# Last sampling heads beside the first batch's experts, and a new interleaving of the last stages, in a two-layer decoder

### Which function is being tuned?

```python
# layer 0, cross attention: 16 heads of 8, 5 sampled places per query and head
loc_x = mod(ref + off + loc, sign_lens); i0 = floor(ix); i1 = i0 + 1
sk = 0.5 * (w0 * gather(Kh, i0) + w1 * gather(Kh, i1))      # the same for sv
attn = softmax(einsum('bhqd,bhqkd->bhqk', Qh / sqrt(HD), sk))
ctx = einsum('bhqk,bhqkd->bhqd', attn, sv);  y = ctx @ Wo.T + bo

# layer 0, feed-forward: 8 routed experts (2 per token) and a shared one, F = 512
top_v, top_i = top_k(softmax(flat @ gate_W.T), 2)
routed = sum_e gates[:, e] * ((silu(flat @ w1_e) * (flat @ w3_e)) @ w2_e)
y = 0.5 * shared + 0.5 * routed

# layer 1: linear attention with rotations; cross attention over 77 rows; then
def fp4_linear(x, w): return fp4_quant_dequant(x) @ fp4_quant_dequant(w).T   # blocks of 16
y = fp4_linear(silu(fp4_linear(x, w_gate)) * fp4_linear(x, w_up), w_down)    # width 352
```

### Which lines change?

- Only heads 0 to 27 are sampled in the loop of their own. The last four stand beside the first slots of the first batch's experts (`HEADS_AT`), and from head 26 on two PSUM buffers (banks 4/5 and 6/7) take turns in place of three.
- The first batch's experts use one bank for gate (1) and one for up (2), where they had two of each; the transposed slots have bank 3.
- One numbering p of all positions (28 heads, 57 slots for each batch, 160 after) replaces the pairs of tables. `settle(0)` ends at p = 37, `settle(1)` at 77, the rotations at 92 and ready at 100.
- The tail has 127 steps in place of 77. The last projection, norm, quantising of x and feed-forward of a batch go by halves of two tiles (`HALF`), one step for each stage of a quantiser, and the halves and batches are interleaved by `TAIL_AT`. The batches have buffers of their own: the second batch's lie in the expert weights' space.
- GpSimd weighs three groups of four heads of batch 1 in settle, and single heads of batch 0 only; the weighting of single heads of batch 1 goes.

```diff
-        PREPARE, SETTLE, READY, TAIL = 10, 29, 20, 77
-        EARLY, LATE = 30, 29
+        PREPARE, SETTLE, READY = 10, 29, 20
+        CROSS, HALF, TILE_STEP = 30, (53, 90), 16
+        TAIL = 127
...
-        S_BANKS = ((4, 5), (0, 1, 2))
-        PT_BANKS = ((6,), (3, 4))
-        Y_BANKS = ((7,), (5, 6))
...
+        S_BANKS = ((4, 5), (0, 1))
+        PT_BANKS = ((6,), (2,))
+        Y_BANKS = ((7,), (3,))
+        PROJ_BANK = ((6, 5), (4, 1))
+        XT_BANK = ((7, 7), (7, 0))
+        GU_BANKS = (((4, 5), (4, 5)), ((5, 6), (0, 1)))
+        HT_BANK = ((6, 6), (7, 2))
+        DOWN_BANK = ((7, 7), (4, 3))
...
-        G_BANKS = ((1, 2), (1,))
-        U_BANKS = ((4, 5), (2,))
-        XG_BANK = (6, 3)
+        G_BANKS = ((1,), (1,))
+        U_BANKS = ((2,), (2,))
+        XG_BANK = (3, 3)
...
-        SETTLE_FIRST = (9, 9, 10, 10, 10, 15, 19, 17, 17, 18, 18, 19, 19, 20, 21, 21, 22, 24, 24, 25, 26, 26, 27, 28, 28,
-                        29, 30, 30, 31)
-        SETTLE_HALF = (25, 25, 26, 26, 31, 31)
-        SETTLE_AT = (1, 0, 1, 2, 2, 2, 5, 7, 9, 10, 11, 13, 13, 15, 17, 18, 19, 20, 21, 22, 25, 26, 26)
-        ROTATIONS = (27, 29, 31, 33, 35, 37, 39, 41, 43)
-        READY_AT = (28, 30, 32, 34, 36, 38, 40, 42, 44, 45, 46, 47, 48, 49, 50, 51, 52, 53, 54, 55)
...
+        FIRST, PAIRED = 28, 26
+        MOE = (FIRST, FIRST + SLOTS_MOE)
+        LAST = FIRST + 2 * SLOTS_MOE
+        END = LAST + 160
...
+        HEADS_AT = (28, 33, 34, 35, 36, 38)
+        SETTLE_AT = (
+            (9, 12, 12, 12, 12, 16, 19, 18, 18, 18, 18, 19, 19, 21, 21, 21, 22, 24, 24, 25, 25, 25, 26, 28, 28, 28,
+             29, 30, 37),
+            (37, 37, 39, 40, 40, 40, 42, 44, 46, 47, 47, 47, 47, 50, 54, 56, 56, 58, 60, 60, 60, 60, 60, 61, 61, 64,
+             67, 74, 77))
+        ROTATIONS_AT = (51, 55, 64, 65, 69, 77, 86, 88, 92)
+        READY_AT = (65, 68, 72, 79, 85, 87, 88, 93, 94, 94, 95, 95, 95, 96, 96, 96, 96, 98, 100, 100)
+        TAIL_AT = (
+            (92, 95, 95, 97, 97, 102, 102, 102, 102, 105, 105, 105, 108, 109, 109, 111, 115, 118, 119, 120, 123, 123,
...
+             171, 176, 176, 176, 179, 180, 183, 184, 184, 184, 184, 188, 188, 188, 149, 149, 151, 152,
...
+            (142, 142, 143, 143, 143, 145, 145, 145, 145, 146, 146, 147, 148, 150, 151, 152, 152, 153, 153, 156, 156,
...
+             248, 248, 250, 252, 258, 262, 264, 264, 264, 264, 266, 266, 266, 266, 266, 272))
+        SET_BANK = (3, 4)
...
+        def buffer_before(n):
+
+            return n - BUFFERS if n < PAIRED else n - 2
+
+        def sampled(n):
+
+            a = (4, 6, 0)[n % BUFFERS] if n < PAIRED else (4, 6)[n % 2]
+            return psum[:, a:a + 2, :].rearrange("p a (t c) -> p (a t) c", t=2)
...
@@ TensorE: the last projection by halves, and the steps of the feed-forward
+                for h in range(2):
+                    if k == HALF[h]:
+                        if b:
+                            pe.wait_ge(f_done, NT)
+                        pe.wait_ge(e_ytok, 2 * b + (h + 1 if b else 2))
+                        for t in (2 * h, 2 * h + 1):
+                            ins = mm(bank[PROJ_BANK[b][h]][:, t * D:t * D + D], yT[:, b, t * P:t * P + P], ew[:, 3 * D:4 * D])
+                        ins.then_inc(e_y, 1)
+                    elif k == HALF[h] + 14:
+                        pe.wait_ge(f_xq, 2 * b + h + 1)
...
+                for t in range(NT):
+                    at = k - HALF[t // 2] - TILE_STEP - 5 * (t % 2)
+                    if at == 0:
+                        gate_up(b, t)
+                    elif at == 12:
+                        turn_hidden(b, t)
+                    elif at == 14:
+                        down(b, t)
...
@@ TensorE: experts, heads and the order of the whole
             def experts(b, beside):
 
+                pe.wait_ge(ln_xT[b], 3)
...
-            for n in range(HEADS):
+            def head(n):
+
+                if n < HEADS:
+                    gather(n)
+
+            def others(p):
+                beside(p, head, prepare, settle, rotations, ready, tail)
+
+            for n in range(FIRST):
...
-                gather(n)
-                beside_samples(n, prepare, settle)
+                head(n)
+                others(n)
 
             pe.wait_ge(ld_moe, 48)
-            pe.wait_ge(x_vread, B * H)
...
-            experts(0, beside_first)
-            experts(1, beside_second)
-            for k in range(TAIL):
-                for j in late_steps(k):
-                    tail(0, j)
-                tail(1, k)
+            pe.wait_ge(x_kread, PAIRED - 2)
+            pe.wait_ge(x_vread, PAIRED - 2)
+            for b in range(B):
+                experts(b, lambda s: others(MOE[b] + s))
+            for p in range(LAST, END):
+                others(p)
```

More of the change, by code:

```diff
@@ L236, in program, with carve_late @@
         shares = sb("shares", [P, H * NT, NK, 2])
+        def carve_late(at, shape):
+            n = int(np.prod(shape[1:]))
+            names = [f"d{i}" for i in range(len(shape) - 1)]
+            flat = wR.rearrange("p r w -> p (r w)")[:, at:at + n]
+            return flat.rearrange(f"p ({' '.join(names)}) -> p {' '.join(names)}",
+                                  **{k: v for k, v in zip(names[1:], shape[2:])}), at + n
+        xq1, at = carve_late(0, [P, NT, D])
+        hq1, at = carve_late(at, [P, 2, FI])
+        hqT1, at = carve_late(at, [P, 2, 3, P])
+        qx1, at = carve_late(at, [P, 4, 2 * P])
+        qt1, at = carve_late(at, [P, 4, FI])
+        sg1, at = carve_late(at, [P, 2, FI])
+        hf1, at = carve_late(at, [P, 2, FI])
+        qamax1, at = carve_late(at, [P, 3, 76])
+        qx0 = xSlot.rearrange("p i t k -> p (i t k)").rearrange("p (i k) -> p i k", i=4)
+        xqs, hqs, hqTs, sgs, hfs = (xq, xq1), (hq, hq1), (hqT, hqT1), (sg, sg1), (hf, hf1)
+        quant_x, quant_h, quant_max = (qx0, qx1), (qt, qt1), (qamax, qamax1)
         placesD = nc.dram_tensor("placesD", (B, NO, S), BF16, kind="Internal").ap()
@@ L332, in late_steps @@
-        def late_steps(k):
-            return range(*(min(TAIL, EARLY + j * (TAIL - EARLY) // LATE) for j in (k, k + 1)))
+            return (4 * b + 3, 3, SET_BANK[b], tail_banks(b)[3], tail_banks(b)[3])[layer]
+        S_BANKS = ((4, 5), (0, 1))
[6 more added lines that the diff above has]
+        DOWN_BANK = ((7, 7), (4, 3))
@@ new lines, in program, with beside @@
+        ROTATIONS_AT = (51, 55, 64, 65, 69, 77, 86, 88, 92)
+        READY_AT = (65, 68, 72, 79, 85, 87, 88, 93, 94, 94, 95, 95, 95, 96, 96, 96, 96, 98, 100, 100)
+        TAIL_AT = (
[14 rows of a table added]
+        SET_BANK = (3, 4)
+        def beside(p, head, prepare, settle, rotations, ready, tail):
+            for i in range(len(HEADS_AT)):
+                if HEADS_AT[i] == p:
+                    head(FIRST + i)
+            for k in range(PREPARE):
+                if PREPARE_AT[k] == p:
+                    prepare(1, k)
+            for b in range(B):
+                for k in range(SETTLE):
+                    if SETTLE_AT[b][k] == p:
+                        settle(b, k)
+            for k in range(len(ROTATIONS_AT)):
+                if ROTATIONS_AT[k] == p:
+                    rotations(k)
+            for k in range(READY):
+                if READY_AT[k] == p:
+                    ready(k)
+            for b in range(B):
+                for k in range(TAIL):
+                    if TAIL_AT[b][k] == p:
+                        tail(b, k)
@@ L336, in by_tanh, with nothing @@
+        def nothing(*_):
+            pass
         def by_tanh(b, i):
@@ L507, in _, with next_tile @@
-            first_tiles(1)
-            next_tiles(1)
+            def next_tile(b, j):
+                if j + RW < TILES:
+                    expert_weights(b, j + RW)
+                store_slots(b, j)
+                if j % 4 == 2 and j // 4 + 2 < GROUPS:
+                    slot_rows(b, j // 4 + 2)
+            for n in range(min(HEADS, FIRST + SLOTS - 2)):
+                places_of(n)
+            sp.wait_ge(r_tiles, 1)
+            for j in range(RW):
+                expert_weights(0, j)
@@ new lines, in _ @@
+            for n in range(FIRST + SLOTS - 2, HEADS):
+                places_of(n)
+            sp.wait_ge(r_scat, 16 * 2 * NT)
+            slot_rows(0, 0)
+            slot_rows(0, 1)
+            for j in range(TILES):
+                if j == 6:
+                    sp.wait_ge(x_sampled, B * H)
+                    sp.dma_start(causal[:], d["causal"]).then_inc(ld_rot, 16)
+                    sp.dma_start(blockMask[:], d["blockMask"]).then_inc(ld_rot, 16)
+                    sp.dma_start(rowHead[:], d["rowHead"]).then_inc(ld_rot, 16)
+                    sp.dma_start(ctxRows[:], d["ctxRows"]).then_inc(ld_rot, 16)
+                    sp.dma_start(lnw[:], d["lnw"]).then_inc(ld_rot, 16)
+                    sp.dma_start(lnb[:], d["lnb"]).then_inc(ld_rot, 16)
+                next_tile(0, j)
@@ L509, in _ @@
+            sp.wait_ge(r_tiles, 2)
```

(136 more changed lines are left out.)

219 lines of the change are left out of this document (61 added, 158 removed), and 10 rows, old and new, of the table TAIL_AT.

### What does the profiler show before the change?

How to read it: one execution, slowest core, us unless ns; L and a number is a source line. 1 busy time by engine, 2 the same in 40 slices (tenths; PEclk the granted TensorE clock), 3 DMA queues, 4 the chain that set the end, 5 groups by cost and what they waited for, 6 DMA issues and landing times.

```text
span 485.9 us, 9683 instructions
## 1 busy us (share of the span) xinstructions
PE 353.2 (73%) x3875; PEld 284.1 (58%) x3875; DVE 305.6 (63%) x727; ACT 138.0 (28%) x284; POOL 94.0 (19%) x106
## 2 busy tenths in 40 slices
PE   6999797738737778879858999917766265896255
PEld 3658687638722568879457799705435144674134
DVE  5567789998875546973305235417524989385785
ACT  1210233212313034233202423404670111273121
POOL 4252102301236310500412021152010301000100
PEclk9976555556556798989979999977978575599585
DMA  8907445725218325852562676010000000000000
GB/s 236 289 2 188 130 127 170 187 89 161 63 46 324 109 71 179 307 169 77 193 230 87 199 246 217 23 44 0 1 1 0 0 1 7 16 1 1 1 1 22
DMA packets 26346, 51.22 MB, mean 105 GB/s; under 512 B 3403, under 2 KB 18092, under 8 KB 26302
## 3 DMA queue, kind: packets, MB, share of 16 engines
q1 hardware_dynamic: 25278, 48.50, 31.9%
q0 software_dynamic: 1024, 2.10, 1.3%
HBM read 44.92 MB, written 5.67 MB: 104 GB/s over the span
## 4 chain that ended last, share of the span: by engine, by line
PE 33%; DVE 24%; ACT 6%; issue 5%; POOL 4%; DMA 3%; SPq 1%; POOLq 0%; DVEq 0%; ACTq 0%
PE psum L1444 27%; PE psum L1859 2%; DMA xSlot<-xD 2%; PE psum L1874 2%; ACT shared L656 2%; POOL yGot L609 1%; DVE xn L911 1%; DVE scratch L957 1%; DVE stats L899 1%; DVE scratch L959 1%; DVE shared L950 1%; DVE hidden L1242 1%; DVE qamax L944 1%; DVE x L1258 1%; DVE shared L963 1%
## 5 line engine op out<-in xcount | busy, mean ns | idle before, releaser
L1444 PE MATMUL psum<-shared 78*128 78x32 bf16 (+2 forms) x2142 | 109.1, 207 | 46.5 <-DVE shared L1062 29.9
L1444 PEld LDWEIGHTS psum<-shared 78*128 78x128 bf16 (+1 forms) x2142 | 91.4, 118 | 54.3 <-DVE scratch L1071 25.8
L1444 PE MATMUL psum<-xgT,wR 128*128 128x128 f32 x480 | 63.9, 288 | 2.3 <-ACT xgT L656 1.6
L1242 DVE TENSOR_TENSOR hidden<-gSilu,psum 128x512 f32<-128x512 f32 x37 | 25.3, 686 | 60.2 <-PE psum L1444 58.7
L1444 PEld LDWEIGHTS psum<-xgT,wR 128*128 128x128 f32 x480 | 60.9, 205 | 3.2 <-issue 2.1
L526 POOL TENSOR_SCALAR varEps<-moments 128x4 f32<-128x4 f32 x14 | 3.6, 261 | 178.1 <-DVE moments L902 178.1
L704 ACT COPY shared<-psum 128x320 f32<-128x320 f32 x32 | 22.8, 739 | 44.8 <-DVE scratch L1071 44.5
L1444 PE MATMUL psum<-wR,hidden 128*128 128x128 f32 x240 | 32.6, 279 | 3.5 <-DVE hidden L1242 2.6
L656 ACT ACTIVATE shared<-psum 128x384 f32<-128x384 f32 (+2 forms) x68 | 24.8, 397 | 35.3 <-PE psum L1897 23.4
L760 ACT ACTIVATE gSilu<-psum 128x512 f32<-128x512 f32 x37 | 22.1, 597 | 37.4 <-PE psum L1444 32.2
L1444 PEld LDWEIGHTS psum<-wR,hidden 128*128 128x128 f32 x240 | 29.3, 192 | 5.1 <-DVE hidden L1242 3.6
(11 more groups left out here) (243 smaller groups left out, 583.0 us busy)
## 6 DMA issues: line engine op xcount, KB each, us to landing
wR<-in_wE SPq DMA_DIRECT2D x30, 768.0 KB, 4.5
shared<-placesD SPq DMA_DIRECT2D x32, 400.0 KB, 3.9
xD<-ySlot SPq DMA_DIRECT2D x2, 960.0 KB, 9.2
yD<-ySlot SPq DMA_DIRECT2D x30, 64.0 KB, 4.1
xSlot<-xD SPq DMA_DIRECT2D x6, 256.0 KB, 4.3
wS<-in_wS SPq DMA_DIRECT2D x1, 768.0 KB
x<-in_x SPq DMA_DIRECT2D x2, 256.0 KB, 3.3
out<-x SPq DMA_DIRECT2D x8, 64.0 KB, 1.6
```

Source lines behind the costliest of these rows:

```text
L1242: dve.tensor_tensor(h, gSilu[:, n % 2, :], u, ALU.mult).then_inc(m_h, 1)
L1444: return pe.matmul(o, lhsT, rhs, start=start, stop=stop)
```

### How long did it take before?

| | |
|---|---|
| median of 3 runs | 483.01 us (481.34 to 484.01) |
| profiled execution, its own time | 487.71 us |
| its span | 485.9 us |
| TensorE busy | 353.2 us (73%) |
| VectorE busy | 305.6 us (63%) |
| ScalarE busy | 138.0 us (28%) |
| GpSimd busy | 94.0 us (19%) |
| mean granted TensorE clock | 0.767 |
| HBM over the span | 104 GB/s |

### What did the forecast say?

Where the change acts, the prediction took chains between engines and VectorE's queue as the bound, not one full engine. Its terms, -11 + 2 - 9 = -18 us, gave 465 us, range 452 to 478.

### Did it help?

Run time went down by 3.5%.

The changed kernel takes 466.03 us (464.1 to 468.42) against 482.99 us before: ratio 0.9654, 95% interval 0.9601 to 0.9707. The span of the profiled execution goes from 485.9 to 464.6 us, 21.3 us less. TensorE's busy time is as it was (353.2 and 352.2 us), and so is VectorE's (305.6 and 307.3 us): what went is idle time. The profiled execution of the kernel before took 487.7 us and that of the changed kernel 466.4, so the spans lie some 4 us further apart than the medians (17.0 us), and a cut of one trace against another carries a few us of such spread.

The account below looks back on a forecast made before the run.

Parts of the forecast that it names:

- this term: End, 311.0 to 485.9 us: batch 0's feed-forward beside batch 1's softmax, halves overlapping with finer steps; 9 us saved.
- The halves: End, 311.0 to 485.9 us: halves overlap with finer steps; counted within the 9 us saved there, no size alone.
- The last heads beside the shared expert: From 119.3 to 171.3 us: last heads laid over the shared expert, 52.0 us become 41, so 11 us go.
- Single gate and up banks: First batch's expert tiles: one bank each for gate and up adds 2 us.
- The forecast of no change from the first routed tile to the last expert matmul: Tile stretches, 171.3 to 311.0 us, stay as they are, TensorE being busy 120.7 of 139.7 us.
- The slower case: VectorE's settling holds hidden products; TensorE stalls 1.7 us in 15 tiles, 25 us against 18 saved: 490 us; chance slower 0.09.

### Why the time came out as predicted, and where the sum was wrong

The prediction was 465 us and the kernel takes 466. The direction and the size are right, but every term of the sum was off, and that they made up for each other is luck.

**The main cause is the order of the two batches' steps in layer 1.** With the new order of layer 1 and the order up to the experts as it was (the old front), the kernel took 0.9765 of the time before. With all of the change but the old order of layer 1, it took 1.0006 of it, and the full change 0.9654. So the new order is worth 2.4% with the old front and 3.5% with the new one, 11 to 17 us. It acts behind the experts: from the last expert matmul to the end it is 174.0 us before and 154.0 after, with the same work (VectorE 108.9 and 110.5 us, TensorE 104.5 and 102.8 us).

Every engine goes through its steps in one fixed order, so a step of the first batch that stands ahead of one of the second delays it, needed or not. Three groups of VectorE's instructions mark where the second batch stands: the adding of its gathered expert rows (its last start), the norm inside its linear attention (its first start) and the last maximum of its softmax (the last start of the group). Before (duration ns, first and last start us):

```profile
L1258 DVE SCALAR_TENSOR_TENSOR x<-yGot,gates,x x16: 346/347/352, 256.7 to 328.3; 128x128 f32<-128x128 f32 x16
L1308 DVE TENSOR_SCALAR yTok<-psum,moments,rstd x4: 405/406/406, 384.4 to 385.4; 128x128 f32<-128x128 f32 x4
L1371 DVE TENSOR_REDUCE peak<-psum x32: 447/471/480, 313.1 to 440.9; 128x4 f32<-128x308 f32 x32
```

After:

```profile
L1299 DVE SCALAR_TENSOR_TENSOR x<-yGot,gates,x x16: 343/346/353, 243.8 to 335.2; 128x128 f32<-128x128 f32 x16
L1349 DVE TENSOR_SCALAR yTok<-psum,moments,rstd x4: 402/402/410, 363.1 to 364.0; 128x128 f32<-128x128 f32 x4
L1413 DVE TENSOR_REDUCE peak<-psum x32: 466/478/479, 310.0 to 405.0; 128x4 f32<-128x308 f32 x32
```

They cut the time from the start of the last expert matmul (311.8 us before, 310.5 after) to the end into four parts, here in us for these and three other kernels:

| kernel | to the adding | to the norm | to the last maximum | to the end |
|---|---|---|---|---|
| before | 16.5 | 56.1 | 56.5 | 45.0 |
| changed | 24.7 | 27.9 | 41.9 | 59.6 |
| all new but the old order of layer 1 | 16.6 | 55.3 | 58.7 | 47.4 |
| that, with the first batch's softmax early | 33.8 | 36.3 | 60.7 | 47.4 |
| that, with its feed-forward spread as well | 33.8 | 28.1 | 61.5 | 48.7 |

In the kernel before, the second batch's linear attention takes 56.1 us from the adding to its norm, because the first batch's softmax stands between its steps, and the quantising of the first batch's x right ahead of the norm (378.3 to 384.4 us on VectorE). The changed kernel puts nearly all of that softmax ahead of the adding, where VectorE had waited for the gathered rows: the adding comes 8.2 us later and the norm comes 28.2 us sooner behind it, 20.0 us in all. Behind the norm both still have the first batch's feed-forward to do. Before, it stands ahead of the second batch's softmax (its last addition starts at 417.4 us, the first maximum of that softmax at 422.4). After, the softmax starts at 383.4 us and the feed-forward goes on around and behind it, to 424.3 us: the last maximum comes another 14.6 us sooner, and the last part takes 14.6 us more. That the feed-forward's new place gives these 14.6 us is argued and not shown, as in the last row of the table, with the feed-forward spread over the second batch's steps, that part stayed at 61.5 us.

The prediction gave this term 9 us; behind the experts it was 20. It had one place right (feed-forward of one batch beside softmax of the other), but it did not name the steps that stood in the second batch's linear attention, and it sized the gain by VectorE's idle time beside the softmax and not by when the second batch's next step can start.

**The halves: no gain.** The prediction counted them in its 9 us, with the finer steps. With the halves joined in both batches on the same positions the kernel took 466.3 us, the same. In the last 37.5 us VectorE is busy 26.7 us before and 27.1 of 37.6 us after. The finer steps were not tried alone.

**Filling the wait for the gathered rows gives nothing by itself.** TensorE was nearly idle from 320.0 to 332.3 us before. In the kernel with the new front and the old order of layer 1 (1.0006), putting the first batch's whole softmax there left the time at 0.9995: the adding then came 17.2 us later, which ate most of the 19.0 us won up to the norm. With the first batch's feed-forward also spread evenly over later steps, the kernel took 0.9839, and behind the experts 172.0 us, a quarter of the way from 178.0 to 154.0. The changed kernel fills this wait too, and whether its gain needs that was not tried; nor was it tried which of its positions give the other three quarters.

**The last heads beside the shared expert: 11 us forecast, about 6 measured.** The prediction let the two stretches, from the end of the sampling to the first routed tile, shrink from 52 to 41 us; they shrank to 46.1 (119.5 to 165.6 us). With the old front and all else new, the last expert matmul starts 6.1 us later (316.6 against 310.5 us) and the time is 1.1% longer. The overlap works (TensorE 18.4 of 24.8 us busy from 119.5 to 144.3 us, 14.1 of 28.2 before), but the change put the load of the last head's place matrix behind five expert weight loads of 768 KB on the same queue. It took 11.8 us, from 144.3 to 156.1 us, with VectorE at 2.1 of 11.7 us; 3.7 us of VectorE's idle time there end with this load, 6.0 us with a matmul. Issued ahead of the weights the load took 3.4 us and the kernel ran in 0.9556 of the time before, against 0.9654; the first routed tile started 2.4 us earlier. The prediction never looked at the order of the DMA queue. In the Trainium skill, the page "DMA: Bandwidth & Descriptors", section on queues, rings and completion order, says that on each DMA engine descriptors are consumed in ring order. By that rule a small load behind big ones waits for them; this case's runs agree, with 11.8 us behind 3.8 MB and 3.4 us ahead of them.

**Single gate and up banks: 2 us forecast, nothing measured.** With single banks and the old front the first batch's tiles took 64.4 us, with double banks 64.7 us. No measurement stood behind the 2 us.

**A cost that the sum did not have.** The new order of layer 1 slows the second batch's experts: from the first batch's first gather to the last expert matmul it takes 75.7 us before, 79.5 with the new order and the old front, 81.4 with both, and 76.0 with the new front and the old order. The traces of all five kernels with the new order have 79.2 to 81.4 us there, those of the four others 75.7 to 76.0: it costs some 4 to 5 us, and what in it costs them was not tried. So the spans add up: 6.1 us from the front less 4.8 us (last expert matmul at 316.6 instead of 311.8 us with the old front) and 20.0 us behind the experts are 21.3 us, the difference of the spans. The forecast of no change from the first routed tile to the last expert matmul was missed: it takes 140.4 us before and 145.0 after.

**The slower case** (each product held by VectorE's queue, single banks stalling TensorE in each tile) did not come: TensorE's waits for `hidden` from the first routed tile to 239.5 us are 5.1 us in all. No measurement stood behind the 1.7 us for each tile on which this case rested.

Two things stay open. The new weighting on GpSimd was not tried alone; with it and the single banks, but the old front, the first routed tile starts at 172.8 us, against 171.5 before. And in the old order of layer 1 the new banks, buffers and halves together took 3.9 us more behind the experts than the old ones (177.9 against 174.0 us). Fewer score and transpose banks for the second batch are a candidate, and so are slower matmuls, as TensorE is busy 111.5 us there instead of 104.5 for the same 758 matmuls; both are only argued.

### What carries over to other kernels?

When two independent chains share engines with fixed instruction orders, size a new order by when the later chain's next dependent step can start, not by idle time in the stretch to be filled: filling one hole with a whole softmax gave nothing here, and a new order of all steps of layer 1 took 20 us off the time behind the experts. When steps move in such a table, look at each engine's order, the DMA queue's too: a small load that an engine waits for goes ahead of bulk loads that nobody needs yet.

### What did the runs show of the hardware?

A 400 KB load on the same queue landed in 3.4 us when it was issued ahead of five loads of 768 KB, and in 11.8 us behind them. The granted clock behind the experts was 0.75 of full speed in the kernel before and 0.81 after. TensorE's busy time there changed by 1.7 us only (104.5 and 102.8 us), so between these two the clock is at most a small part of the 20 us. In the kernels with the old order on the new banks it was 0.74, with TensorE busy 111.5 us, and 114.1 us with the softmax early as well; of their distance to the changed kernel a part may be the clock, which was not tried.
